# Four-bit gate and up weights kept bare, with a rescale of the partial sum in PSUM between scale groups, in a fused gated block on one Trainium2 core

## The chip, the core and the metric

One core of a Trainium2 chip runs the whole kernel. Its engines are TensorE (PE, matrix products into PSUM), VectorE (DVE), ScalarE (ACT), GpSimd (POOL) and SyncE (SP, which issues the DMAs); each works through its own list of instructions in order and waits on semaphores that the others raise. The metric is the device time of one execution, in microseconds (us), as the median of several runs.

## The reference, cut to what matters

Two residual blocks follow each other on x of 16 x 256 x 512. The first is a mixing of a context by long convolutions, 32 heads of 8 channels each; the second a gated feed-forward layer whose weights are four-bit numbers with one scale for each group of 128 inputs and each output.

```
x = x + tanh(g_xattn) * mix(ctx, ctx, layernorm(x), ssm_kernel, D, head_dim=8)
x = x + tanh(g_ffn)   * ffn(layernorm(x), ...)

mix:  kv[i,j,h,l] = k[h,i,l] * v[h,j,l]                 # all 64 pairs of a head's channels
      y = causal convolution of kv with ssm_kernel[h]   # length 512, done by FFT in the reference
      out[j,h,l] = sum_i (y + kv * D[h])[i,j,h,l] * q[h,i,l]

ffn:  w_gu = LUT[nibbles] * scales[input // 128, output]     # LUT: 0, 0.5, 1, 1.5, 2, 3, 4, 6 and negatives
      gate, up = x @ w_gu.T  (512 -> 2 x 1408)
      h = silu(gate) * up
      y = h @ w_down.T       (1408 -> 512; same kind of weights, 11 scale groups)
      ffn = y / rms(y)
```

## The kernel before

**Work.** A head has 128 rows (16 batches x 8 channels) of 512. Its convolution is a product with Toeplitz blocks: 4 output blocks n = 0 to 3, block n needing n + 1 input blocks, so `conv` issues 6, 12, 18 and 24 matmuls of 288 columns. Values that need more than half precision are carried as a high and a low f16 part, and a product is then three matmuls: high x high, high x low, low x high. Heads go in groups of four (`QUAD`); a group's 128 x 4 = 512 rows are then the columns of the feed-forward part, which runs one group behind. The first and the last group have two heads, so 256 columns; seven have four.

**Feed-forward.** Gate and up are 11 tiles each (22 in all) of 128 outputs. A tile sums over 4 input blocks of 128 (which are the scale groups), three matmuls for each: 12 matmuls into one PSUM bank (`products`, L515 to L521). There are four banks for these, `gate0`, `up0`, `gate1`, `up1`. ScalarE takes silu of a gate bank (`silu`), VectorE multiplies it by the up bank (`make_h`), ScalarE rounds that to f16 (`h_high`), VectorE takes the rest (`h_low`). The down product then runs in three parts for each of the group's four row tiles (`down`), ScalarE squares and sums (`square_y`), GpSimd makes the factor, and VectorE adds the result to x (`finish`), which SyncE stores.

**Heads.** For each head: VectorE takes the largest value of the context and the moments of x (`stats`); ScalarE scales the context (`scale_c`) and normalises x (`make_q`); TensorE turns both (`turn_c`, `turn_q`), and ScalarE copies them out of PSUM (`take_c`, `take_q`). GpSimd multiplies the channel pairs (`pairs`), ScalarE rounds them (`pairs_high`), GpSimd takes the rest (`pairs_low`). After each `conv`, VectorE's `weigh` multiplies the convolved pairs by q into `z` (three products, `SLOTS_Z` = 9 slots of 64 in all, L809, L812, L817) and sums the slots (L823). After the fourth, TensorE turns the sums back (`turn_out`), VectorE adds them to x and takes moments (`add_attention`), ScalarE normalises (`normalise`), TensorE turns again (`turn_x`), and ScalarE and VectorE write the two f16 parts that the feed-forward part reads.

**Order.** It is written out by hand. A group has 36 units t; the table `SLOTS` says which stages of the heads fall in which unit, seven units to a head: a convolution in units 0, 2, 4 and 6 of the seven, turns in 1 and 3, `stats` in 5. Every engine's `one_group` walks the units and emits its share. The feed-forward work of the group before is laid beside it: units 0 to 21 hold one gate or up tile each, 22 to 33 the down parts. Silu falls in odd units, `make_h` and `h_high` in even ones from 2, `h_low` in odd ones from 3. Groups 2 to 7 run in a loop, two to a pass; the first two and the last lie outside it.

**Weights.** They are unpacked by VectorE in the lead-in, in four batches for gate and up and three for down (`gate_weights`, `down_weights`, `unpack`), and multiplied there by their scales, which go from SBUF to DRAM and are spread from there over the partitions (`spread_gate_scales`). `w_gu` holds a high and a low part.

Of the kernel before, what the change touches and what calls it, by code (L numbers as in the profile page):

```python
# [33 lines left out]
AX_X = mybir.AxisListType.X  # L34
RMAX = bass.bass_isa.ReduceOp.max
# [17 lines left out]
SLOTS_Z = 9  # L53
# [4 lines left out]
DOWN_PARTS = (range(0, 4), range(4, 8), range(8, IC))  # L58
TB = 2
# [4 lines left out]
for _q in range(QUAD):  # L64
# [7 lines left out]
    SLOTS[_b + 6] += [("conv", _q, 3)]  # L72
    if _q:
        SLOTS[_b + 3] += [("turn_out", _q - 1)]
        SLOTS[_b + 6] += [("turn_x", _q - 1)]
SLOTS[30] += [("turn_out", QUAD - 1)]
SLOTS[33] += [("turn_x", QUAD - 1)]
# [14 lines left out]
def gate_words(batch):  # L92

    first, count = GATE_BATCHES[batch]
    return TB * first * 2 * P // 4, TB * count * 2 * P // 4
# [52 lines left out]
def flamingo_block(nc, x, ctx, g_xattn, g_ffn, taps, skip, gu_packed, gu_scales, dn_packed, dn_scales,  # L148
                   identity, out):
    with ExitStack() as es:  # L150
# [6 lines left out]
        def sem(name):  # L157
# [4 lines left out]
        gu_rows = nc.dram_tensor("gu_rows", [2, LB, 2 * INNER], F16, kind="Internal").ap()  # L162
# [3 lines left out]
        w_gu = sb("w_gu", [P, 2, LB, 2 * INNER], F16)  # L166
# [13 lines left out]
        z = sb("z", [P, 2, 2, SLOTS_Z * HALF], F32)  # L180
# [17 lines left out]
        scales = sb("scales", [P, (GU + IC) * LB], F16)  # L198
        scale_parts = sb("scale_parts", [P, 4, (GU + IC) * LB], F32)
        scale16 = sb("scale16", [P, 2, (GU + IC) * LB], F16)  # L200
# [5 lines left out]
        GW = TB * 2 * INNER // 4  # L206
        DW = DB * L // 4
        packed_gu = x1[:, 1].rearrange("p q l -> p (q l)").bitcast(I32)[:, 0:GW]
        packed_dn = square[:, :, :].rearrange("p a l -> p (a l)").bitcast(I32)[:, 0:DW]

        VW = TB * MAX_COLS // 4
        x_words = xn_cols[:, 1].rearrange("p a c s -> p (a c s)").bitcast(I32)
        unpacked = x_words[:, 0:4 * VW]
        early_rows = x1[:, 0].rearrange("p q l -> p (q l)").bitcast(I32)
        late_rows = x1[:, 1].rearrange("p q l -> p (q l)").bitcast(I32)
        sizes = [early_rows[:, 0:VW], late_rows[:, GW:GW + VW]]
        signs = [early_rows[:, VW:2 * VW], x_words[:, 4 * VW:5 * VW]]
        h_flat = h[:, :, :, :].rearrange("p a c s -> p (a c s)")
        gu_scale = h_flat[:, 0:2 * TB * 2 * INNER].rearrange("p (a t o) -> p a t o", a=2, t=TB)
# [6 lines left out]
         GATE_S, H_S, INV, INV2, EPS3) = range(18)  # L226
# [5 lines left out]
        y_bank = pair_bank[1]  # L232
# [18 lines left out]
        gu_spread = [sem(f"gu_spread{n}") for n in range(len(GATE_BATCHES))]  # L251
# [75 lines left out]
        def _(sp):  # L327
# [259 lines left out]
        def _(act):  # L587
# [508 lines left out]
```

## Time and profile before

| | us |
|---|---|
| median of 3 runs | 1100.26 (1100.02 to 1100.30) |
| the profiled execution | 1101.33 |
| its span, first to last instruction | 1099.5 |
| TensorE busy | 997.6 (91%) |
| VectorE busy | 804.4 (73%) |
| GpSimd busy | 422.5 (38%) |
| ScalarE busy | 352.1 (32%) |
| mean granted TensorE clock | 0.971 |

Busy time is a share of the whole span, but the span has parts that differ: a lead-in in which weights are unpacked and the first heads run, the loop with its even periods, and an end. So the profile is read by stretches: busy time of each engine in a window, then single instructions in the order of time with what each waited for. In the 40 slices of the page TensorE stands at 0 to 5 tenths in the first five and at 8 or 9 in nearly all others.

### The profile page before, as it was taken

What the parts mean: (1) busy time and instruction counts of PE and PEld (TensorE: products, weight loads), DVE (VectorE), ACT (ScalarE), POOL (GpSimd) and SP (SyncE); (2) the same over time, 40 slices, a digit from 0 to 9 for tenths busy, and PEclk for the clock granted to TensorE, in tenths of its full rate; (3) what the DMA queues carried; (4) which work ended last, traced back from release to release, by engine and by line L of the source; (5) the groups of instructions that cost most, each with busy time, mean ns of one, the idle gap of its engine ahead of it and who ended that gap; (6) DMA issues with size and microseconds to landing.
All of it is one profiled execution on the core that took longest, in us unless ns stands there. A gap on an engine that the chain in (4) does not pass through costs nothing.

```text
span 1099.5 us, 16452 instructions
## 1 busy us (share of the span) xinstructions
PE 997.6 (91%) x5864; PEld 589.5 (54%) x5864; DVE 804.4 (73%) x1339; ACT 352.1 (32%) x586; POOL 422.5 (38%) x487
## 2 busy tenths in 40 slices
PE   0244598999999999999999999999999999999997
PEld 0123477555555555455555555555555555555484
DVE  4999999688866897488856897488857897575121
ACT  2202343333323433234333333234323343312121
POOL 3514454335354444235344444334434444400100
PEclk9956799999999999999999999999999999999999
DMA  4513011020101111110001111110101110100000
GB/s 119 114 41 74 20 40 30 21 58 30 30 21 48 30 30 39 53 37 29 30 20 48 31 32 36 60 30 29 30 26 57 32 32 19 39 1 1 20 20 19
DMA packets 29449, 40.56 MB, mean 37 GB/s; under 512 B 4856, under 2 KB 16760, under 8 KB 29368
## 3 DMA queue, kind: packets, MB, share of 16 engines
q1 hardware_dynamic: 29368, 39.47, 13.1%
q8 instruction: 52, 0.85, 0.3%
q14 instruction: 29, 0.24, 0.1%
HBM read 30.92 MB, written 8.54 MB: 36 GB/s over the span
## 4 chain that ended last, share of the span: by engine, by line
PE 83%; DVE 11%; issue 3%; DMA 1%; SPq 1%; POOL 0%; ACT 0%; DVEq 0%; ACTq 0%; POOLq 0%
PE conv L511 19%; PE up L520 6%; PE up L521 6%; PE up L519 6%; PE gate L519 6%; PE gate L520 6%; PE gate L521 6%; PE up L559 3%; PE up L558 3%; PE gate L558 3%; PE gate L559 3%; PE up L557 3%; PE gate L557 3%; PE turn_b L463 2%; PE turn_a L463 2%
## 5 line engine op out<-in xcount | busy, mean ns | idle before, releaser
L511 PE MATMUL conv<-pair_hi,t_in 128*128 128x288 f16 x1280 | 239.2, 295 | 44.3 <-DVE z L817 36.0
L823 DVE TENSOR_REDUCE o_cols<-z 128x128 f32<-128x1152 f32 x128 | 275.9, 2156 | 4.4
L290 POOL TENSOR_TENSOR pair<-c_cols 128x1024 f32<-128x1024 f32 x64 | 144.0, 2249 | 239.0 <-ACT c_cols L606 239.0
L511 PEld LDWEIGHTS conv<-pair_hi,t_in 128*128 128x128 f16 x1280 | 126.7, 100 | 103.9 <-DVE z L817 41.9
L809 DVE TENSOR_TENSOR z<-conv,q_cols 128x512 f32<-128x512 f32 x128 | 88.0, 687 | 104.3 <-PE conv L511 98.6
L298 POOL TENSOR_TENSOR pair_lo<-pair,pair_hi 128x1152 f16<-128x1152 f32 x64 | 153.9, 2423 | 4.4 <-ACT pair_hi L622 4.4
L519 PE MATMUL up<-xn_cols,w_gu 128*128 128x512 f16 (+1 forms) x396 | 141.3, 357 | 0.0
L520 PE MATMUL up<-xn_cols,w_gu 128*128 128x512 f16 (+1 forms) x396 | 141.3, 357 | 0.0
L521 PE MATMUL up<-xn_cols,w_gu 128*128 128x512 f16 (+1 forms) x396 | 141.3, 357 | 0.0
L519 PE MATMUL gate<-xn_cols,w_gu 128*128 128x512 f16 (+1 forms) x396 | 140.7, 355 | 0.3 <-DVE x L870 0.3
L520 PE MATMUL gate<-xn_cols,w_gu 128*128 128x512 f16 (+1 forms) x396 | 140.7, 355 | 0.0
L521 PE MATMUL gate<-xn_cols,w_gu 128*128 128x512 f16 (+1 forms) x396 | 140.7, 355 | 0.0
L511 PE MATMUL conv<-pair_lo,t_in 128*128 128x288 f16 x640 | 135.2, 294 | 0.0
L651 ACT ACTIVATE h<-h 128x512 f16<-128x512 f32 (+1 forms) x99 | 57.5, 581 | 221.8 <-DVE h L859 221.8
L865 DVE TENSOR_TENSOR h<-h 128x512 f16<-128x512 f32 (+1 forms) x99 | 83.7, 846 | 19.7 <-ACT h L651 19.7
L645 ACT ACTIVATE silu_g<-gate,const 128x512 f32<-128x512 f32 (+1 forms) x99 | 63.0, 636 | 105.9 <-PE gate L521 105.9
L622 ACT ACTIVATE pair_hi<-pair 128x1152 f16<-128x1152 f32 x64 | 74.5, 1164 | 55.0 <-POOL pair L292 55.0
L859 DVE SCALAR_TENSOR_TENSOR h<-up,const,silu_g 128x512 f32<-128x512 f32 (+1 forms) x99 | 67.9, 686 | 24.1 <-PE up L521 21.9
L723 POOL TENSOR_TENSOR head_small<-head_small,const 128x1 f32<-128x1 f32 x32 | 20.5, 640 | 141.3 <-DVE head_small L843 141.1
L511 PEld LDWEIGHTS conv<-pair_lo,t_in 128*128 128x128 f16 x640 | 64.4, 101 | 18.0
L812 DVE TENSOR_TENSOR z<-conv,q_cols 128x384 f32<-128x384 f32 x128 | 70.1, 548 | 0.0
L557 PE MATMUL gate<-w_dn,h 128*128 128x512 f16 x176 | 66.7, 379 | 0.0
(118 smaller groups left out, 1400.4 us busy)
## 6 DMA issues: line engine op xcount, KB each, us to landing
c_in<-ctx SPq DMA_DIRECT2D x64, 128.0 KB
x_in<-x SPq DMA_DIRECT2D x64, 128.0 KB
t_in<-toeplitz_taps SPq DMA_DIRECT2D x32, 256.0 KB, 3.3
out<-x SPq DMA_DIRECT2D x64, 128.0 KB
h<-gu_rows SPq DMA_DIRECT2D x6, 384.0 KB, 8.8
h<-dn_rows SPq DMA_DIRECT2D x4, 320.0 KB, 5.7
x<-gu_packed SPq DMA_DIRECT2D x1, 704.0 KB, 4.2
h<-gu_rows SPq DMA_DIRECT2D x2, 256.0 KB, 12.3
```

The lines of the kernel that those rows point to most:

```text
L290: eng.tensor_tensor(pair32[:, g, 0:4 * HALF].rearrange("p g (d c) -> p g d c", d=4), spread(first, 0, 4), spread(first, 8, 4), ALU.mult).t ...
L298: eng.tensor_tensor(pair_lo[:, q % 2, g, :], pair32[:, g, :], pair_hi[:, q % 2, g, :], ALU.subtract).then_inc(pairs_lo, 1)
L511: mm = pe.matmul(conv_bank[:, half, 0:PAIRS], w, m[:, q % 2, 2 * b + half, :], start=(b == 0 and part == 0 and m is pair_hi), stop=(b == n ...
L519: pe.matmul(bank, sta(0), mov(0), start=(k == 0), stop=False)
L520: pe.matmul(bank, sta(0), mov(1), start=False, stop=False)
L521: mm = pe.matmul(bank, sta(1), mov(0), start=False, stop=(k == len(steps) - 1))
L557: pe.matmul(bank, h[:, 0, c, rows], w_dn[:, 0, c, :], start=(c == 0), stop=False)
L622: act.activation(pair_hi[:, q % 2, 4 * n:4 * n + 4, :], pair32[:, 4 * n:4 * n + 4, :], ACT.Copy).then_inc(pairs_hi, 1)
L809: dve.tensor_tensor(spread(terms[:, :, 0:HALF], HALF + 8, 4), spread(y, HALF, 4), spread(ql, 0, 4), ALU.mult).then_inc(z_filled, 1)
L812: dve.tensor_tensor(spread(terms[:, :, 5 * HALF:6 * HALF], HALF, 3), spread(conv_bank[:, :, HALF:2 * HALF], HALF, 3), spread(q_cols[:, q % ...
L823: dve.tensor_reduce(o_cols[:, q % 2, n, :].rearrange("p (g c) -> p g c", g=2), terms.rearrange("p g (s c) -> p g c s", s=SLOTS_Z), AX_X, A ...
L865: dve.tensor_tensor(h[:, 1, u, cols], h32[:, u % 2, cols], h[:, 0, u, cols], ALU.subtract).then_inc(h_lo, 1)
```

## The change

- `w_gu` holds the bare four-bit values in one f16 part. A gate or up tile goes in four steps, one for each scale group, of two matmuls (values x high, values x low). Between steps ScalarE multiplies the bank in place by the ratio of this group's scale to the next one's (`rescale`, a column of `step_scale`); the last scale is applied by silu and by `make_h`.
- Steps of four tiles interleave: block m holds step 3 of tile m - 3, step 2 of tile m - 2, step 1 of tile m - 1 and step 0 of tile m (`steps_of`). There are 25 blocks instead of 22 tiles, and the down parts begin beside the last three (`DOWN_AT`); they use three banks instead of two.
- `make_h` moves to odd units from 5, `h_high` and `h_low` to even units from 6; on ScalarE the stages of the heads come ahead of the feed-forward work of a unit, `normalise` goes one unit later ("norm"), `scale_c` and `make_q` one unit later ("rows").
- The products of `weigh` go into pairs: `z` has five slots of 64 pairs, a product writes every second word, and the sum runs over pairs and slots (1280 elements instead of 1152; one half-slot stays zero).
- The scales of gate and up need no trip through DRAM; the packed bytes lie twice in SBUF (1408 KB loaded instead of 704), and a batch of `gate_weights` is seven instructions. SyncE's first loads are in another order.

The core of the diff:

```diff
+def steps_of(block):
+    return [(block - k, k) for k in range(LB - 1, -1, -1) if 0 <= block - k < GU]
-            def products(bank, steps):
-                for k, (sta, mov) in enumerate(steps):
-                    pe.matmul(bank, sta(0), mov(0), start=(k == 0), stop=False)
-                    pe.matmul(bank, sta(0), mov(1), start=False, stop=False)
-                    mm = pe.matmul(bank, sta(1), mov(0), start=False, stop=(k == len(steps) - 1))
+            def gate_up_step(grp, tile, k):
+                u, up = tile // 2, tile % 2
...
+                if k > 0:
+                    pe.wait_ge(step_scaled, grp.n * PER_GROUP + SCALED[tile, k - 1])
...
                 elif u > 1 and up:
                     pe.wait_ge(h_ready, f + u - 1)
                 elif u > 1:
                     pe.wait_ge(silu_done, f + u - 1)
+                bank = pair_bank[u % 2][up][:, grp.columns()]
+                w = w_gu[:, k, tile * P:(tile + 1) * P]
+                pe.matmul(bank, w, xn_cols[:, grp.parity, 0, k, grp.columns()], start=(k == 0), stop=False,
+                          skip_group_check=(k > 0))
+                mm = pe.matmul(bank, w, xn_cols[:, grp.parity, 1, k, grp.columns()], start=False, stop=True,
+                               skip_group_check=(k > 0))
+                if k < LB - 1:
+                    mm.then_inc(step_done, 1)
...
+            def rescale(grp, tile, k):
+                u, up = tile // 2, tile % 2
...
+                act.wait_ge(step_done, grp.n * PER_GROUP + SCALED[tile, k])
+                bank = pair_bank[u % 2][up][:, grp.columns()]
+                act.activation(bank, bank, ACT.Copy,
+                               scale=step_scale[:, k, up * IC + u:up * IC + u + 1]).then_inc(step_scaled, 1)
...
-                terms = z[:, n % 2]
-                dve.tensor_tensor(spread(terms[:, :, 0:HALF], HALF + 8, 4), spread(y, HALF, 4), spread(ql, 0, 4),
+                first, second = z[:, n % 2, :, :, 0], z[:, n % 2, :, :, 1]
+                dve.tensor_tensor(spread(first[:, :, 0:HALF], 2 * (HALF + 8), 4), spread(y, HALF, 4), spread(ql, 0, 4),
                                   ALU.mult).then_inc(z_filled, 1)
...
                 dve.tensor_reduce(o_cols[:, q % 2, n, :].rearrange("p (g c) -> p g c", g=2),
-                                  terms.rearrange("p g (s c) -> p g c s", s=SLOTS_Z), AX_X,
+                                  z[:, n % 2].rearrange("p g (s c) w -> p g c s w", s=SLOTS_Z), AX_XY,
                                   ALU.add).then_inc(o_ready, 1)
...
+                dve.tensor_scalar(words[64:P], words[64:P], 4, None, ALU.logical_shift_right).then_inc(bits_done, 1)
+                dve.wait_ge(bits_done, bits[0] + 1)
+                dve.tensor_scalar(size, words, 0x07070707, None, ALU.bitwise_and).then_inc(bits_done, 1)
+                dve.tensor_scalar(sign, words, 3, 0x40404040, ALU.logical_shift_left,
+                                  ALU.bitwise_and).then_inc(bits_done, 1)
+                dve.wait_ge(bits_done, bits[0] + 3)
+                dve.tensor_tensor(size, size, sign, ALU.bitwise_or).then_inc(bits_done, 1)
+                dve.wait_ge(bits_done, bits[0] + 4)
+                for late in range(2):
...
+                dve.tensor_scalar(w_gu[:, :, cols], w_gu[:, :, cols], 2.0 ** 14, None, ALU.mult).then_inc(w_scaled, 1)
...
-                        if u % 2 == 0 and 2 <= u <= 2 * IC:
-                            make_h(grp.prev(), u // 2 - 1)
-                        if u % 2 == 1 and 3 <= u <= 2 * IC + 1:
-                            h_low(grp.prev(), (u - 3) // 2)
+                        if 5 <= u <= 2 * IC + 3 and u % 2 == 1:
+                            make_h(grp.prev(), (u - 5) // 2)
+                        if 6 <= u <= 2 * IC + 4 and u % 2 == 0:
+                            h_low(grp.prev(), (u - 6) // 2)
```

Two places show how the order moves, both in the loop, where the group's third head begins (units 14 and 15). The first is ScalarE: `h` is `h_high`, `c_cols` is `take_c`, `silu_g` is `silu`, and a bank written from itself and `step_scale` is a rescale. Before:

```order
L651 ACTIVATE h<-h 128x512
L644 REGISTER_ALU
L645 ACTIVATE silu_g<-gate,const 128x512
L145 REGISTER_ALU
L605 ACTIVATE c_cols<-turn_a 128x8x64
L606 ACTIVATE c_cols<-turn_a 128x8x32
```

And now:

```order
L678 ACTIVATE h<-h 128x512
L670 REGISTER_ALU
L672 ACTIVATE gate<-gate,step_scale 128x512
L670 REGISTER_ALU
L672 ACTIVATE up<-up,step_scale 128x512
L670 REGISTER_ALU
L672 ACTIVATE gate<-gate,step_scale 128x512
L169 REGISTER_ALU
L624 ACTIVATE c_cols<-turn_a 128x8x64
L625 ACTIVATE c_cols<-turn_a 128x8x32
L661 REGISTER_ALU
L662 ACTIVATE silu_g<-gate,step_scale 128x512
```

Three rescales now stand between the `h_high` of unit 14 and the `take_c` of unit 15, and silu follows `take_c` instead of leading it. The second place is VectorE at the same units: `xn_cols` is the low part of the normalised rows, `h` from `up` is `make_h`, `h` from `h` is `h_low`, and `z` and `o_cols` are the weigh. Before:

```order
L848 TENSOR_TENSOR xn_cols<-turn_b,xn_cols 128x4x128
L856 REGISTER_ALU
L859 SCALAR_TENSOR_TENSOR h<-up,const,silu_g 128x512
L801 ISA
L145 ISA
L804 REGISTER_ALU
L809 TENSOR_TENSOR z<-conv,q_cols 128x2x4x64
L812 TENSOR_TENSOR z<-conv,q_cols 128x2x192
L817 TENSOR_TENSOR z<-conv,q_cols 128x2x64
L821 ISA
L823 TENSOR_REDUCE o_cols<-z 128x128
L865 TENSOR_TENSOR h<-h 128x512
```

And now:

```order
L896 TENSOR_TENSOR h<-h 128x512
L831 ISA
L169 ISA
L834 REGISTER_ALU
L839 TENSOR_TENSOR z<-conv,q_cols 128x2x4x64
L842 TENSOR_TENSOR z<-conv,q_cols 128x2x192
L847 TENSOR_TENSOR z<-conv,q_cols 128x2x64
L851 ISA
L853 TENSOR_REDUCE o_cols<-z 128x128
L886 REGISTER_ALU
L889 SCALAR_TENSOR_TENSOR h<-up,step_scale,silu_g 128x512
```

`make_h` stood ahead of the weigh and `h_low` behind it; now `h_low` stands ahead of the weigh and `make_h` behind it.

## Rows read from the trace of the kernel before

**Rows 1.** The page's chain that ended last, by engine.

```profile
PE 83%; DVE 11%; issue 3%; DMA 1%; SPq 1%; POOL 0%; ACT 0%; DVEq 0%; ACTq 0%; POOLq 0%
```

**Rows 2.** Busy time by window: length, each engine's busy time (instructions), clock, DMA, GB/s.

```profile
20.00:62.00 42.00, 7.53 (x30) 4.84 (x30) 34.42 (x40) 10.15 (x15) 23.88 (x19) 0.89 0.50 106
140.00:181.50 41.50, 35.98 (x297) 29.38 (x296) 40.50 (x74) 18.35 (x34) 24.02 (x24) 0.97 0.14 39
213.76:335.61 121.85, 121.85 (x702) 69.54 (x701) 93.13 (x150) 42.95 (x70) 52.12 (x60) 1.00 0.12 35
361.97:389.19 27.22, 27.22 (x162) 15.92 (x161) 22.40 (x38) 10.93 (x17) 12.59 (x12) 1.00 0.12 33
```

**Rows 3.** Timeline, one gate tile and behind it: start, length, instruction, idle before.

```profile
458.55 0.38 PE L519 MATMUL gate<-xn_cols,w_gu 128*128 128x512 f16 x1
...
460.92 0.38 PE L521 MATMUL gate<-xn_cols,w_gu 128*128 128x512 f16 x1
...
461.34 0.69 ACT L645 ACTIVATE silu_g<-gate,const 128x512 f32<-128x512 f32 x1 [3.06 <-PE gate L521]
...
461.92 0.59 ACT L605 ACTIVATE c_cols<-turn_a 128x512 f32<-128x512 f32 x1
```

**Rows 4.** Groups by shape, ScalarE: count, busy us, mean ns, idle before.

```profile
L645 ACT ACTIVATE silu_g<-gate,const 128x512 f32<-128x512 f32 x77 | 52.7, 684 | 101.2 <-PE gate L521 101.2
L651 ACT ACTIVATE h<-h 128x512 f16<-128x512 f32 x77 | 48.4, 628 | 187.7 <-DVE h L859 187.7
L628 ACT ACTIVATE xn_rows<-x,head_small 128x512 f32<-128x512 f32 x32 | 27.4, 856 | 94.9 <-POOL head_small L725 94.9
L599 ACT ACTIVATE q_rows<-x_in,head_small 128x512 f32<-128x512 f32 x32 | 26.1, 816 | 28.6 <-POOL head_small L706 28.6
...
L645 ACT ACTIVATE silu_g<-gate,const 128x256 f32<-128x256 f32 x22 | 10.3, 469 | 4.7 <-PE gate L521 4.7
```

**Rows 5.** Groups by shape, VectorE's two large reductions.

```profile
L823 DVE TENSOR_REDUCE o_cols<-z 128x128 f32<-128x1152 f32 x128 | 275.9, 2156 | 4.4
...
L780 DVE TENSOR_REDUCE head_small<-c_in 128x1 f32<-128x512 f32 x32 | 21.6, 676 | 4.1 <-DMA c_in<-ctx 4.1
```

**Rows 6.** Timeline of VectorE, one weigh with make_h behind it, in the loop.

```profile
369.83 0.69 DVE L809 TENSOR_TENSOR z<-conv,q_cols 128x512 f32<-128x512 f32 x1 [0.82 <-PE conv L511]
...
371.21 2.20 DVE L823 TENSOR_REDUCE o_cols<-z 128x128 f32<-128x1152 f32 x1
373.33 0.74 DVE L859 SCALAR_TENSOR_TENSOR h<-up,const,silu_g 128x512 f32<-128x512 f32 x1
373.99 0.74 DVE L834 SCALAR_TENSOR_TENSOR x<-turn_a,head_small,x_in 128x512 f32<-128x512 f32 x1
```

**Rows 7.** Timeline of VectorE, the lead-in, and where a pass of the loop begins.

```profile
17.11 0.36 DVE L889 TENSOR_SCALAR x<-x 128x384 int32<-128x384 int32 x1
...
27.69 7.61 DVE L923 TENSOR_TENSOR w_gu<-xn_cols,h 128x3072 f16<-128x3072 f16 x2 [7.40 <-DMA h<-gu_rows]
...
41.90 0.68 DVE L780 TENSOR_REDUCE head_small<-c_in 128x1 f32<-128x512 f32 x1
...
47.12 2.30 DVE L889 TENSOR_SCALAR x<-x 128x384 int32<-128x384 int32 x1
...
62.51 0.68 DVE L809 TENSOR_TENSOR z<-conv,q_cols 128x512 f32<-128x512 f32 x1
...
73.72 0.27 DVE L889 TENSOR_SCALAR x<-x 128x256 int32<-128x256 int32 x1
...
78.39 0.68 DVE L809 TENSOR_TENSOR z<-conv,q_cols 128x512 f32<-128x512 f32 x1
...
463.15 0.69 DVE L809 TENSOR_TENSOR z<-conv,q_cols 128x512 f32<-128x512 f32 x1 [2.85 <-issue]
```

**Rows 8.** Chain of waits in time order, the last feed's first and last matmul.

```profile
1052.41 0.28 PE gate L519
...
1092.81 0.23 PE up L559
```

More of the change, by code:

```diff
@@ L536, in gate_or_up @@
                     pe.wait_ge(silu_done, f + u - 1)
-                o = (2 * u + up) * P
-                steps = [(lambda part, b=b: w_gu[:, part, b, o:o + P],
-                          lambda part, b=b: xn_cols[:, grp.parity, part, b, grp.columns()]) for b in range(LB)]
-                products(pair_bank[u % 2][up][:, grp.columns()], steps).then_inc(up_done if up else gate_done, 1)
+                bank = pair_bank[u % 2][up][:, grp.columns()]
[6 more added lines that the diff above has]
+                    mm.then_inc(step_done, 1)
+                elif up:
+                    mm.then_inc(up_done, 1)
+                else:
+                    mm.then_inc(gate_done, 1)
             def down(grp, s, part):
@@ L576, in one_group @@
                             turn_x(grp, q)
[L577 to L580 removed]
+                    if tiles and 0 <= u < BLOCKS:
+                        for tile, k in steps_of(u):
+                            gate_up_step(grp.prev(), tile, k)
+                    if tiles and u in DOWN_AT and DOWN_AT[u][0] < len(tiles):
+                        place, part = DOWN_AT[u]
+                        down(grp.prev(), tiles[place], part)
             pe.wait_ge(ident_in, 16)
@@ L676, in one_group @@
                             x_high(grp, q)
+                        elif stage == "norm":
+                            normalise(grp, q)
+                        elif stage == "rows":
+                            scale_c(grp, q)
+                            make_q(grp, q)
+                    if tiles and 6 <= u <= 2 * IC + 4 and u % 2 == 0:
+                        h_high(grp.prev(), (u - 6) // 2)
+                    if tiles and SQUARE_AT.get(u, QUAD) < len(tiles):
+                        square_y(grp.prev(), tiles[SQUARE_AT[u]])
+                    if tiles and 0 <= u < BLOCKS:
+                        for tile, k in steps_of(u):
+                            if k < LB - 1:
+                                rescale(grp.prev(), tile, k)
+                            elif tile % 2 == 0:
+                                silu(grp.prev(), tile // 2)
                     for stage, q, *n in grp.stages(t):
@@ L914, in gate_weights @@
                 else:
[L915 to L924 removed]
+                    dve.wait_ge(w_scaled, batch)
```

229 lines of the change are left out of this document (113 added, 116 removed).

## The prediction, written before the changed kernel was run

> **What bounds the kernel now.** I read the chain of waits first: 83% of the chain that ended last is TensorE, 11% VectorE [rows 1]. Then the windows, a stretch at a time: a full group (four heads, and the feed-forward part of the four before) takes 121.85 us, and TensorE is busy in all of it, at a granted clock of 1.00, that is 2.4 GHz; VectorE has 93.13 us of work in it, ScalarE 42.95, GpSimd 52.12 [rows 2]. There are six such periods in a row (the loop), then one with two heads and a full feed. Ahead of them lies a lead-in of 213.8 us in which VectorE sets the pace (34.42 of 42.00 us, 40.50 of 41.50 us [rows 2]); behind them one feed of 256 columns alone, 1052.41 to 1093.04 us [rows 8].
>
> One head's seven units (the stretch between two first convolutions) take 27.22 us, with VectorE at 22.40 and ScalarE at 10.93 [rows 2]. So before the change ScalarE has 16 us to spare in each, VectorE 5.
>
> **Part 1, matmuls.** Gate and up drop one product of three: 22 tiles x 4 groups = 88 fewer per group. Twelve of them start at 458.55 to 460.92, so 2.37/11 = 0.2155 us each [rows 3]; 88 x 0.2155 = 18.96 us. TensorE's work is then 102.9 us a group, if it never waits. It lies wholly on the path in the six periods.
>
> **Part 2, rescales.** 66 a group are added to ScalarE: PSUM to PSUM, 512 columns, scale from a column. No row shows that. Nearest is silu, which reads PSUM with a column's scale: 684 ns, 469 at 256 columns [rows 4]. Back to back ScalarE starts the next instruction 0.58 us after a silu (461.34, 461.92 [rows 3]), 0.11 less than it lasts. From below: a copy of 512 columns, 628 ns [rows 4], less 0.11, 0.52. From above: the whole of a silu plus the hand-over seen there (the matmul ends at 460.92 + 0.38 = 461.30, silu starts at 461.34 [rows 3]), and a longer write, 0.9. I take 0.55, by the silu row. Per seven units: 21 x 0.55 = 11.6 us on top of 10.93 of busy time, less some 0.1 us of overlap for each of the old 17: 20.9 us in all. TensorE has 27.22 - 7 x 4 x 0.2155 = 21.2 us there. So the spare time of ScalarE is gone, and it is in the chain four times per tile: step, rescale, step. A step's rescale is free to start 0.16 + 0.04 us after its last issue, and takes 0.6; the next step of that tile is three steps, 1.29 us, later, plus what convolutions lie between.
>
> **Part 3, the weighing.** Reduce: 1152 elements at 256-byte steps take 2156 ns; 512 side by side take 676 [rows 5]. With 0.15 fixed that is 1.74 and 1.03 ns an element. Pairs make it 1280: from 1.47 (side by side) to 2.4 us (no gain). I take 1.5: two of three hops go. The three products now write every second word. The only row with such a step is ScalarE's xn_rows, which reads at 8 bytes: 856 ns against 816 for q_rows [rows 4]. So 0 to +0.7 us per weigh (0.7 is all 1024 elements at the reduce's 1.74); I take 0. A weigh then holds VectorE 1.38 (369.83 to 371.21) + 1.45, against 1.38 + 2.12 [rows 6].
>
> Here the Trainium skill speaks against the change: Vector Engine (DVE) Microarchitecture Reference, section Measured stream behaviour on trn2, says that a port keeps full rate only on runs of two adjacent words from an 8-byte boundary, and about 1.7 ns a column where the destination hops. The reduce's 1.74 ns agrees; for the products it would add the 0.7 us. Advanced Engine Details and Errata, section SBUF Cachelines, asks only for two hits in a 16-byte line, which an 8-byte step gives; by it the products cost nothing more.
>
> **Part 4, the order.** This decides. Silu falls in odd units, make_h in odd units from 5, h_high and h_low in even ones from 6, and VectorE's h_low stands ahead of the weigh of its unit. TensorE's last step of an odd block needs that unit's make_h. In the head that starts at unit 14 the weighs are in even units too. Followed with the durations above, from TensorE's end of block 13 at 0: ScalarE is through its rescales at 1.5, h_high at 2.1, h_low at 2.7; only then comes the weigh of the convolution that ended at 0.74, to 5.55; make_h (0.66 [rows 6]) to 6.25. Block 14 ends at 2.55, unit 15's turn and three steps at 4.3; its last step waits for 6.3: 2.0 us lost. In TensorE's queue convolution 1 and the whole of unit 16 stand behind that step; behind a rescale that waits on ScalarE stand the next rescales and then take_c, on which GpSimd's pairs wait. In units 16 to 18 ScalarE has take_q, two pair_hi and the norm besides nine rescales, so it is late: unit 19, which has no convolution, begins 1.5 us late and loses 2.2 more on its make_h; unit 21 loses 2.3 on the weigh ahead of it. Units 14 to 20 thus take 21.2 + 8.2 = 29.4 us; the head at unit 7, whose weighs lie behind make_h, 21.2 + 2.9; units 0 to 7 lose 4.0 (conv 1 is now reached 2.9 us into the group, and VectorE is held by the last finish till then). Sum 15.1: 102.9 + 15.1 = 118. The loop's turn adds: VectorE begins 2.85 us late there [rows 7], on some periods with conv 1 waiting for it; 1 us a group. 119 against 121.85: 2.9 us saved, of 19.
>
> **Part 5, the lead-in.** Removed from VectorE: the wait of 7.40 us for the spread scales and the two products that follow (7.61 us for the first pair), with half of each unpacking. The four batches take 18.2 us (17.11 to 27.69 + 7.61 = 35.30), 6.6 (to 41.90), 15.4 (47.12 to 62.51) and 4.7 (73.72 to 78.39) [rows 7]. Seven instructions a batch remain, 768 words at about twice the 0.36 us of 384: 4.2 us; but beside GpSimd's pairs such a one took 2.30 us [rows 7], and that is how the second and third will meet them: 4.2, 10, 12 and 2.9. The weigh at 78.39 then starts near 62. From there to group 1 eight weighs gain 0.65 each, but partly on waits for TensorE: 18 us in all. Group 1 is VectorE's in its first half: 16 x 0.65, less what TensorE takes over at the end: 8.
>
> **Part 6, the end.** The seventh full feed has two heads: 8 saved (7.8 at unit 14 by the same walk; after that ScalarE's 2.2 us a unit stands against 2.59 before, and some is lost where downs begin). The last feed has 256 columns: three rescales at 0.375 and half a silu and h_high make 1.47 us a unit, against 12 x 0.108 = 1.3 of TensorE; 22 units and part of the downs hidden: 3 us longer.
>
> **Sum.** 18 + 8 + 6 x 2.9 + 8 - 3 = 48.4. The profiled execution took 1101.33 us (span 1099.5); the median of the runs is 1100.26, 1.07 lower. 1101.33 - 48.4 = 1052.9, as a median 1052.
>
> **Rivals.** (A) TensorE stays the bound. For it: no engine's work reaches 102.9 us in a group (ScalarE about 82, VectorE 83), and a wait early in a group may be made up by slack later. Against it: the steps are in order on every engine, and 66 of ScalarE's 88 instructions for a feed now hand a bank straight back to TensorE. With no wait at all a group saves 19, full feeds 7 x 19 = 133, lead-in and group 1 26: 1101.33 - 159 + 3 = 945; with half of the waits 1101.33 - 26 - 6 x 10.5 - 11 + 3 = 1004. Chance 0.24 for anything under 1015.
>
> (B) The products pay for their 8-byte steps: +0.7 us a weigh, all the reduce gained. Then the make_h waits grow by it: about 5 us a group, so each of the six is 2 longer than before; lead-in 12, group 1 2, seventh feed 5: 1101.33 - 12 - 2 + 12 - 5 + 3 = 1097. That is also what the skill's page on the DVE gives. Against it the 40 ns of xn_rows, which is another engine's read. Chance 0.12.
>
> (C) ScalarE becomes the bound, and the kernel slower. Units 0 to 24 hold 66 rescales and 33.6 us of other ScalarE work (11 silu and 9 h_high, 11, and 3.6 heads at 6.3, which is 10.93 less its silu and h_high); units 25 to 33 hold 27.2 of TensorE (96 down products, two convolutions, three turns). At 1.0 us a rescale: 66 + 33.6 + 27.2 + 2 = 129, 7 longer x 6 = 42, last feed 10 longer, lead-in and group 1 shrink to 22: 1131. It decides from about 0.95 us. For it: each rescale waits for its own step, reads and writes one PSUM bank and counts its wait in a register in the loop. Against it: silu, with the same read and the same kind of scale, takes 0.684 [rows 4]. Chance 0.08.
>
> The forecast, most of the matmul gain lost to waits of TensorE on make_h and rescales, has 0.56, with 1015 to 1080 as its own range: half or a quarter more of the 15 us either way, and 12 to 25 for the lead-in. A measurement of this kernel tells about 0.2% from no change. Under the forecast and A it is faster; B straddles (0.07 faster, 0.03 same, 0.02 slower); C is slower. Faster 0.87, same 0.03, slower 0.10. The range, 980 to 1098, leaves out the better half of A and C.
>
> **What would show it.** Right: the group's period in the loop near 119 us with TensorE's waits, which were absent, named after VectorE's make_h (h) and ScalarE's rescale; ScalarE near 80 us busy a group; rescales at 0.6 to 0.7 us; reduce near 1.5; products unchanged at 0.69, 0.55, 0.28; the first w_gu written before 25 us. Wrong: a period under 108 with TensorE unbroken (A), a product of 512 elements above 0.9 us (B), rescales above 0.9 (C), or a granted clock under 1.00 in the loop, which the waits could bring: it is 0.89 in 20 to 62 us, where TensorE is busy 7.53 of 42 us [rows 2]; I reckon with none, since 35.98 of 41.50 us busy still has 0.97.

## The result, and the profile after

The changed kernel takes 1112.63 us (median of 4 runs, 1106.73 to 1114.98) against 1100.14 for the kernel before beside it: a ratio of 1.0106, 95% interval 1.0065 to 1.0146. It is slower by 1%; 1052 us was forecast. The profiled execution took 1111.39 us, its span 1109.6.

From the starts of TensorE's matmuls in both traces (the first convolution of a group, the first matmul of the last feed):

| stretch, us | before | after | measured | forecast |
|---|---|---|---|---|
| up to group 1 | 117.61 | 101.70 | -15.9 | -18 |
| group 1 | 95.98 | 107.49 | **+11.5** | **-8** |
| six periods (groups 2 to 7) | 733.0 | 752.6 | **+19.6** | **-17.4** |
| the two-head group with a full feed | 102.79 | 94.90 | -7.9 | -8 |
| last feed | 43.28 | 45.99 | +2.7 | +3 |
| sum | | | +10.0 | -48.4 |

Three rows of five came as forecast, within 2.1 us. The whole miss is in two: group 1 and the six periods.

The chain that ended last answers to [rows 1]:

```profile
PE 37%; issue 21%; DVE 19%; ACT 13%; POOL 8%; DVEq 1%; DMA 0%; ACTq 0%; SPq 0%; POOLq 0%
```

TensorE had 83% of it and has 37; the rest goes round through the other engines. The windows answer to [rows 2] (length, busy time of PE, PEld, DVE, ACT and POOL with instructions, granted clock, DMA share, GB/s): a stretch of the lead-in, group 1, one period of the loop, and in it about the seven units of the second head. The last row is group 1 of the kernel before.

```profile
20.00:62.00 42.00, 13.63 (x72) 8.97 (x72) 33.97 (x47) 10.65 (x16) 27.21 (x23) 0.84 0.08 24
101.70:209.19 107.49, 83.93 (x547) 55.78 (x546) 79.97 (x152) 61.18 (x132) 47.97 (x50) 0.90 0.08 23
712.11:838.03 125.92, 109.91 (x612) 60.36 (x613) 86.36 (x150) 79.77 (x136) 52.63 (x60) 0.97 0.12 34
738.65:765.48 26.83, 24.22 (x138) 13.65 (x137) 22.41 (x39) 23.32 (x40) 12.19 (x12) 0.94 0.12 33
...
117.61:213.59 95.98, 85.38 (x635) 64.47 (x634) 85.61 (x153) 37.65 (x66) 48.78 (x51) 0.95 0.10 28
```

TensorE has 88 matmuls fewer a period (612 from the start of one period to the next, against 700 before), is busy 109.91 of 125.92 us, and no engine is full: the period is set by engines that wait for each other. Its clock, 1.00 before in such a period, is 0.97 here; in group 1 it is 0.90, against 0.95 before. The groups by shape (count, busy us, mean ns, idle before) answer to [rows 4, 5]:

```profile
L853 DVE TENSOR_REDUCE o_cols<-z 128x128 f32<-128x1280 f32 x128 | 190.2, 1486 | 4.4
L672 ACT ACTIVATE gate<-gate,step_scale 128x512 f32<-128x512 f32 x231 | 157.4, 681 | 40.1 <-PE gate L548 40.0
L896 DVE TENSOR_TENSOR h<-h 128x512 f16<-128x512 f32 x77 | 96.9, 1259 | 131.3 <-ACT h L678 131.3
L839 DVE TENSOR_TENSOR z<-conv,q_cols 128x512 f32<-128x512 f32 x128 | 87.8, 686 | 70.0 <-PE conv L520 64.5 <-issue 5.4
L842 DVE TENSOR_TENSOR z<-conv,q_cols 128x384 f32<-128x384 f32 x128 | 70.1, 548 | 0.0
L847 DVE TENSOR_TENSOR z<-conv,q_cols 128x128 f32<-128x128 f32 x128 | 35.9, 280 | 0.0
L672 ACT ACTIVATE gate<-gate,step_scale 128x256 f32<-128x256 f32 x66 | 32.6, 494 | 3.8 <-PE gate L548 3.5
```

Every single cost is near its forecast (reduce 1486 ns, rescale 681, products 686, 548 and 280), but one: `h_low` (L896). The same row of the kernel before reads:

```profile
L865 DVE TENSOR_TENSOR h<-h 128x512 f16<-128x512 f32 x77 | 72.3, 939 | 12.9 <-ACT h L651 12.9
```

It lasted 939 ns and lasts 1259, and VectorE's idle time ahead of it went from 12.9 us to 131.3. In one period (712.11 to 838.03; who waited for whom, us in total, times, longest):

```profile
DVE h L896 <- ACT h L678: 17.5, 9, 5.1
...
PE up L546 <- DVE h L889: 7.1, 6, 2.5
...
PE conv L520 <- DVE z L847: 3.5, 3, 1.5
...
PE gate L548 <- issue: 1.8, 1, 1.8
PE up L546 <- ACT up L672: 1.7, 1, 1.7
...
PE gate L546 <- ACT gate L672: 1.2, 3, 0.6
```

The timeline of all engines in units 14 to 17, and of the next such step, shows what the wait is part of (start, length, instruction, idle before):

```profile
764.07 0.69 DVE L896 TENSOR_TENSOR h<-h 128x512 f16<-128x512 f32 x1 [0.43 <-ACT h L678]
...
767.46 0.74 DVE L889 SCALAR_TENSOR_TENSOR h<-up,step_scale,silu_g 128x512 f32<-128x512 f32 x1
...
768.26 0.39 PE L546 MATMUL up<-xn_cols,w_gu 128*128 128x512 f16 x1 [1.77 <-DVE h L889]
...
768.90 0.66 ACT L672 ACTIVATE up<-up,step_scale 128x512 f32<-128x512 f32 x1 [0.66 <-PE up L548]
769.31 2.24 POOL L318 TENSOR_TENSOR pair<-c_cols 128x1024 f32<-128x1024 f32 x1
769.49 0.62 ACT L678 ACTIVATE h<-h 128x512 f16<-128x512 f32 x1
...
769.93 0.41 PE L520 MATMUL conv<-pair_hi,t_in 128*128 128x288 f16 x2
...
770.14 1.96 DVE L896 TENSOR_TENSOR h<-h 128x512 f16<-128x512 f32 x1 [1.94 <-ACT h L678]
...
772.02 0.68 DVE L839 TENSOR_TENSOR z<-conv,q_cols 128x512 f32<-128x512 f32 x1
...
773.40 1.49 DVE L853 TENSOR_REDUCE o_cols<-z 128x128 f32<-128x1280 f32 x1
...
774.80 0.74 DVE L889 SCALAR_TENSOR_TENSOR h<-up,step_scale,silu_g 128x512 f32<-128x512 f32 x1
...
775.60 0.39 PE L546 MATMUL up<-xn_cols,w_gu 128*128 128x512 f16 x1 [1.37 <-DVE h L889]
...
779.87 1.36 DVE L896 TENSOR_TENSOR h<-h 128x512 f16<-128x512 f32 x1 [2.41 <-ACT h L678]
...
784.73 0.39 PE L546 MATMUL up<-xn_cols,w_gu 128*128 128x512 f16 x1 [2.54 <-DVE h L889]
```

This is a ring. `make_h` (767.46) frees the up bank; TensorE starts the step that waited 1.77 us for it, at 768.26; a rescale waits for that step (768.90); `h_high` stands behind the rescale (769.49); `h_low` waits for `h_high` (770.14); the weigh, whose convolution's last matmuls had been issued from 769.93 on, stands behind `h_low` (772.02); the next `make_h` stands behind the weigh (774.80), and TensorE's next such step starts at 775.60. One turn is 775.60 - 768.26 = 7.34 us for two units. TensorE stands still in it for 1.37. Both the wait of `h_low` for `h_high` (1.94 us) and its length count in the turn: it lasted 1.96 us here and 1.36 at 779.87, where the one at 764.07 took 0.69. With 0.69 at 770.14 the stall of 1.37 would be about 0.1 us (an estimate from these rows); the stall of 1.77 came behind an `h_low` of 0.69, and of the 2.54 at 784.73 the greater length can explain at most 0.67.

Behind some of TensorE's waits the clock falls (a wait that comes before the first fall, and windows of 2 us, in the same period):

```profile
753.33 0.39 PE L546 MATMUL up<-xn_cols,w_gu 128*128 128x512 f16 x1 [1.66 <-ACT up L672]
...
754.11:756.11 2.00, 2.00 (x8) 0.76 (x7) 1.11 (x1) 2.00 (x5) 1.75 (x1) 0.71 0.00 0
756.11:758.11 2.00, 2.00 (x10) 1.23 (x9) 1.97 (x9) 0.57 (x1) 0.00 (x0) 0.50 0.00 0
...
784.11:786.11 2.00, 1.38 (x8) 0.86 (x9) 1.97 (x6) 0.66 (x1) 0.00 (x0) 0.89 0.00 0
786.11:788.11 2.00, 2.00 (x10) 1.25 (x9) 0.35 (x5) 1.11 (x2) 1.09 (x4) 0.50 0.04 8
```

0.50 is 1.2 GHz. The first stretch comes 1.6 us after a wait of 1.66 us for a rescale (to 753.33), the second 0.9 us after one of 2.54 for `make_h` (to 784.73). Not every wait is followed by one: none came behind the 1.77 us to 768.26.

Adding up the spacing of all matmuls splits a period. "Unbroken" is their number by the spacing that each kind has where nothing interrupts it (0.2158 us for 512 columns, 0.1225 for 288); "listed" are the waits of the view above; "short" are waits that the view doesn't list and the end of a matmul that each listed one leaves out (0.38 long against a spacing of 0.2158, so 0.16); "half clock" is what matmuls at twice the spacing cost. Means over the six periods of the profiled execution, us, with group 1 beside them (e9's profiled execution is the fastest of its five):

| kernel | period | unbroken | listed | short | half clock | group 1 |
|---|---|---|---|---|---|---|
| before | 122.17 | 121.8 | 0.2 | 0.2 | 0 | 95.98 |
| forecast | 119 | 102.9 | 16.1 | | 0 | 88 |
| after | 125.44 | 102.8 | 15.2 | 4.0 | 3.4 | 107.49 |
| e1 weigh behind make_h | 126.17 | 102.8 | 15.3 | 4.2 | 3.9 | 103.33 |
| e2 no rescale | 119.03 | 102.8 | 13.1 | 2.4 | 0.7 | 98.41 |
| e3 pairs on before | 122.17 | 121.8 | 0.2 | 0.2 | 0 | 88.55 |
| e6 three products | 128.77 | 121.8 | 5.4 | 1.6 | 0 | 106.28 |
| e7 h_low moved | 113.93 | 102.8 | 7.1 | 3.1 | 0.9 | 97.31 |
| e8 e7 and e1 | 115.67 | 102.8 | 9.2 | 2.8 | 0.9 | 97.66 |
| e9 e7, last feed split | 113.13 | 102.8 | 7.2 | 3.1 | 0 | 95.35 |
| e10 e7, no rescale | 111.88 | 102.8 | 6.8 | 1.9 | 0.4 | 94.13 |
| e11 e9, normalise later | 112.09 | 102.8 | 6.0 | 3.3 | 0 | 96.90 |

### The profile page after: what moved, and what is told of

Its sections match the earlier page's. It is cut to its first block, busy times and chain, and to the rows that moved or that the text cites. A ratio compares the mean times of both kernels' runs of the same rounds, so it can differ in the third digit from the quotient of the medians.

```text
span 1109.6 us, 16231 instructions
## 1 busy us (share of the span) xinstructions
PE 908.9 (82%) x5072; PEld 498.3 (45%) x5072; DVE 739.0 (67%) x1323; ACT 658.7 (59%) x1180; POOL 425.3 (38%) x487
## 4 chain that ended last, share of the span: by engine, by line
PE 37%; issue 21%; DVE 19%; ACT 13%; POOL 8%; DVEq 1%; DMA 0%; ACTq 0%; SPq 0%; POOLq 0%
PE conv L520 12%; POOL pair_lo L326 4%; ACT up L672 3%; DVE z L839 3%; ACT h L678 3%; PE up L576 3%; PE up L575 3%; PE up L574 3%; PE gate L574 3%; PE gate L576 3%; PE gate L575 3%; DVE h L889 2%; DVE z L842 2%; PE up L546 2%; ACT gate L672 2%
## 5 line engine op out<-in xcount | busy, mean ns | idle before, releaser
L896 DVE TENSOR_TENSOR h<-h 128x512 f16<-128x512 f32 (+1 forms) x99 | 113.2, 1143 | 170.7 <-ACT h L678 170.6
L672 ACT ACTIVATE gate<-gate,step_scale 128x512 f32<-128x512 f32 (+1 forms) x297 | 190.0, 640 | 43.9 <-PE gate L548 43.5
L672 ACT ACTIVATE up<-up,step_scale 128x512 f32<-128x512 f32 (+1 forms) x297 | 189.9, 639 | 28.1 <-PE up L548 28.0
L546 PE MATMUL up<-xn_cols,w_gu 128*128 128x512 f16 (+1 forms) x396 | 144.8, 366 | 71.3 <-DVE h L889 51.6
L853 DVE TENSOR_REDUCE o_cols<-z 128x128 f32<-128x1280 f32 x128 | 190.2, 1486 | 4.4
L546 PE MATMUL gate<-xn_cols,w_gu 128*128 128x512 f16 (+1 forms) x396 | 143.4, 362 | 13.9 <-ACT gate L672 13.4
L548 PE MATMUL gate<-xn_cols,w_gu 128*128 128x512 f16 (+1 forms) x396 | 142.7, 360 | 3.9 <-issue 3.9
L548 PE MATMUL up<-xn_cols,w_gu 128*128 128x512 f16 (+1 forms) x396 | 143.7, 363 | 0.0
L546 PEld LDWEIGHTS up<-xn_cols,w_gu 128*128 128x128 f16 x396 | 38.7, 98 | 149.5 <-DVE h L889 73.7
L662 ACT ACTIVATE silu_g<-gate,step_scale 128x512 f32<-128x512 f32 (+1 forms) x99 | 65.6, 663 | 46.7 <-PE gate L548 46.5
L546 PEld LDWEIGHTS gate<-xn_cols,w_gu 128*128 128x128 f16 x396 | 38.7, 98 | 76.2 <-ACT gate L672 55.0
L889 DVE SCALAR_TENSOR_TENSOR h<-up,step_scale,silu_g 128x512 f32<-128x512 f32 (+1 forms) x99 | 67.8, 685 | 4.5 <-PE up L548 4.5
```

The source lines that it names most:

```text
L546: pe.matmul(bank, w, xn_cols[:, grp.parity, 0, k, grp.columns()], start=(k == 0), stop=False, skip_group_check=(k > 0))
L548: mm = pe.matmul(bank, w, xn_cols[:, grp.parity, 1, k, grp.columns()], start=False, stop=True, skip_group_check=(k > 0))
L672: act.activation(bank, bank, ACT.Copy, scale=step_scale[:, k, up * IC + u:up * IC + u + 1]).then_inc(step_scaled, 1)
L853: dve.tensor_reduce(o_cols[:, q % 2, n, :].rearrange("p (g c) -> p g c", g=2), z[:, n % 2].rearrange("p g (s c) w -> p g c s w", s=SLOTS_Z ...
L889: dve.scalar_tensor_tensor(h32[:, u % 2, cols], pair_bank[u % 2][1][:, cols], step_scale[:, LB - 1, IC + u:IC + u + 1], silu_g[:, u % 2, c ...
L896: dve.tensor_tensor(h[:, 1, u, cols], h32[:, u % 2, cols], h[:, 0, u, cols], ALU.subtract).then_inc(h_lo, 1)
```

## The experiments

**e1, the weigh behind make_h.** VectorE, `one_group`:

```diff
+                        for q, n in late:
+                            weigh(grp, q, n)
+                        late = []
...
-                        if stage == "conv":
+                        if stage == "conv" and tiles and 4 <= u <= 2 * IC and u % 2 == 0:
+                            late.append((q, n[0]))
+                        elif stage == "conv":
                             weigh(grp, q, n[0])
```

> The changed kernel, but on VectorE the weigh of an even unit (4 to 22) stands behind the next unit's make_h instead of ahead of it. Theory O (order): most of TensorE's 7.1 us of waiting a group on make_h (h) lies in units 14 to 20, where the weighs fall in even units; with them behind, those waits go to about 1 us, and the two stretches at half clock that follow the long waits go too. Period in the loop 125.4 - 6 - 2 = about 117; the whole near 1060 us. Theory S (ScalarE): the rescales hand the banks back late whatever VectorE does; the waits move to ScalarE's rescale (up, gate) and the period stays above 122, the whole above 1090. A wait of the next convolution for the later weigh (conv for z) would show as more than the 3.5 us a group of now.

1109.04 us, ratio 1.0062 (1.0036 to 1.0087). Theory O missed; the period and the whole lie where S had them, but the waits did not move to rescales as S says. They moved to the weigh, which the expectation named as the other way it could go. One period, 710.77 to 837.58:

```profile
PE conv L520 <- DVE z L847: 7.6, 4, 4.4
PE gate L546 <- ACT gate L672: 2.8, 2, 2.2
...
PE up L546 <- DVE h L889: 1.5, 3, 0.6
```

TensorE's wait on `make_h` went from 7.1 to 1.5 as theory O says, but the wait on the weigh rose from 3.5 to 7.6, so the period stayed. Whichever of the two stands first, the other is late. That suggests that what delays both lies ahead of them; e7 tests it. VectorE still waited 17.2 us at `h_low`.

**e2, no rescale.** `step_scaled` isn't waited for, ScalarE takes only silu; the sums carry the last scale alone.

```diff
                 if k > 0:
-                    pe.wait_ge(step_scaled, grp.n * PER_GROUP + SCALED[tile, k - 1])
+                    pass
...
-                            if k < LB - 1:
-                                rescale(grp.prev(), tile, k)
-                            elif tile % 2 == 0:
+                            if k == LB - 1 and tile % 2 == 0:
```

> The changed kernel without any rescale: ScalarE doesn't multiply between steps and TensorE doesn't wait for it, so the sums carry only the last group's scale. Theory O: VectorE's order is as it was, so TensorE still waits 6 to 8 us a group on make_h and 3 on the weigh (z); only the waits on rescales (3 us), part of their small remainders (1.5 us) and the clock's loss (3.4 us) can go: period 116 to 120, the whole 1055 to 1085. Theory S: with ScalarE back to some 35 us a group, h_high and take_c are early, VectorE runs ahead, and the waits on make_h go as well: period under 110, the whole under 1025. Under both, the group behind the lead-in, 107.5 us, gets shorter; if rescales made it longer than the 96.0 of before, it goes to about 90.

1048.53 us, ratio 0.953 (0.9512 to 0.9548); period 119.03, where O had put it. The whole is below O's range: O named no gain in the last feed, which falls from 46.0 to 35.2. Group 1 is 98.4, not about 90. Even with 66 of ScalarE's instructions gone, a period takes 16.2 us more than its matmuls. So the rescales alone are not the main cause.

**e3, the pairs alone, on the kernel before.** `SLOTS_Z` 5, products into pairs, the sum over pairs, as in the change.

> The kernel before with the weigh's pairs alone (five slots of 64 pairs). TensorE sets the loop there, so its period stays at 122 us. Where VectorE sets the pace (the lead-in, 117.6 us, and the group behind it, 96.0 us) each weigh is 0.67 us shorter: 8 weighs and 16 weighs, at most 16 us, and a wait for TensorE takes some of it. Theory: lead-in 4 shorter, the next group 4 to 8 shorter, the whole near 1090. Rival: VectorE's gain falls wholly on waits for TensorE and GpSimd, the whole stays within 3 us of 1100.

1090.57 us, ratio 0.9903 (0.9886 to 0.9919), near where the theory has it: 2.1 us off the lead-in (4 expected), 7.4 off group 1, nothing in the loop. The weigh's part alone thus makes the kernel 1% faster, and the rest of the change lost more than the 1% that the whole lost.

**e6, three products again.** The second product of a step is added twice.

```diff
+                pe.matmul(bank, w, xn_cols[:, grp.parity, 1, k, grp.columns()], start=False, stop=False,
+                          skip_group_check=(k > 0))
```

> The changed kernel with a third matmul in each step again (the second product is added twice), so TensorE's work a group is 121.9 us as before, and all else is as changed. Theory O: three steps take 1.94 us instead of 1.29, so the waits on make_h shrink by 0.65 us each but don't go: period 121.9 + about 10 = 130 to 133, the whole 1140 to 1160. Theory S with slack (the waits come only from steps that are too short for ScalarE): the waits vanish, the clock stays at 1.00, and the period is 122 to 124, the whole within 15 us of 1100. What the period gains over 125.4 is what 19 us of matmuls are still worth in this order.

1141.04 us, ratio 1.0359 (1.0342 to 1.0376). Period 128.77, a little under O's range, the whole in it. One period:

```profile
723.41:853.73 130.32, 123.28 (x701) 68.89 (x701) 86.82 (x150) 82.66 (x136) 52.52 (x60) 1.00 0.11 33
```

This period is the longest of the six. 19.0 us of matmuls lengthen the mean period by 3.3: the rest goes into waits that are there anyway, and of the 3.4 us at half clock nothing is left. With before's amount of TensorE work, the new order and its rescales cost 6.6 us a period more than the old kernel.

**e7, h_low moved** to the end of the odd unit, behind the weigh (and `make_h` waits on `h_lo` for its buffer in place of `h_hi`):

```diff
-                        if 6 <= u <= 2 * IC + 4 and u % 2 == 0:
-                            h_low(grp.prev(), (u - 6) // 2)
+                        if u == 2 * IC + 4:
+                            h_low(grp.prev(), IC - 1)
...
+                    if tiles and 7 <= u <= 2 * IC + 3 and u % 2 == 1:
+                        h_low(grp.prev(), (u - 7) // 2)
```

> The changed kernel, but h_low of a tile stands at the end of the odd unit after its make_h, behind that unit's weigh, instead of at the head of the even unit, ahead of the weigh (the last one stays in unit 26). In the changed kernel VectorE waits 17.5 us a group at h_low for ScalarE's h_high, and with the weigh behind the next make_h (e1) it still waited 17.2 there, and TensorE waited on the weigh instead. Theory H (h_low holds VectorE): that wait falls under 3 us, the weigh starts when its convolution ends, TensorE's waits on make_h and on the weigh fall from 11 to about 4 a group, at least one of the two half-clock stretches goes: period 112 to 116, the whole 1020 to 1045. Theory S (ScalarE's rescales set the pace): the waits turn up at rescales (up, gate) or stay at make_h; period above 120, the whole above 1075.

1032.9 us, ratio 0.9376 (0.9356 to 0.9396): theory H, in all its numbers. One period, 655.06 to 769.52:

```profile
PE gate L546 <- ACT gate L672: 2.4, 3, 1.5
PE conv L520 <- DVE z L847: 2.0, 1, 2.0
...
PE up L546 <- ACT up L672: 1.7, 1, 1.7
...
PE up L546 <- DVE h L889: 0.8, 1, 0.8
```

No wait of VectorE for `h_high` is left in it, TensorE's on `make_h` is 0.8 of 7.1, and the half-clock stretches go from 12 in six periods to 3. Moving one VectorE instruction takes 11.5 us off each period, 2.5 of them from the clock, and 10.2 off group 1. The number of instructions is the same, and `h_low` still lasts 1179 ns on average (L896 with 512 columns). The move takes both `h_low`'s wait and its length out of the weigh's way; no run tells the two apart.

**e8, both moves.**

> Both moves: h_low at the end of the odd unit, and the weigh of an even unit behind the next make_h. Theory H: with h_low out of the way either order serves; the waits on make_h go wholly, those on the weigh (z) are 2 to 4 us a group; within 10 us of the kernel with h_low moved alone. If the weigh is too late for the next convolution all the same, the period stays above 120 with z at over 6 us.

1044.76 us, ratio 0.9488 (0.9472 to 0.9504), 11.9 us slower than e7, just past what H allowed. The wait on `make_h` is gone, as H has it, and that on the weigh is 3.7 us a period against 1.1 in e7: with `h_low` out of the way, to hold the weigh back only costs time.

**e9, the last feed split.** On e7, in the last feed alone, on VectorE (with a semaphore of its own):

```diff
+            def rescale_up(grp, tile, k):
+                u = tile // 2
+                dve.wait_ge(step_done, grp.n * PER_GROUP + SCALED[tile, k])
+                bank = pair_bank[u % 2][1][:, grp.columns()]
+                dve.tensor_scalar(bank, bank, step_scale[:, k, IC + u:IC + u + 1], None, ALU.mult).then_inc(step_scaled_v, 1)
```

> As the kernel with h_low moved alone, and in the last feed, which stands by itself with 256 columns, VectorE does the rescales of the up tiles, ScalarE those of the gate tiles. There a pair of units takes 2.86 us with six rescales on ScalarE in a row, 46.0 us for the feed against 35.2 without rescales. Theory S for this feed (ScalarE bound): a pair needs 2.0 us of ScalarE at most, less than 1.73 of TensorE plus its waits; the feed takes 37 to 40 us, the whole 6 to 9 us less than with h_low moved alone. Rival: the time lies in the hand-over from step to rescale to step, and a split leaves it at 44 or more.

1027.02 us, ratio 0.934 (0.9325 to 0.9356), 5.9 less than e7. The feed takes 42.3 us, 3.7 less than in e7 and between the two theories: ScalarE's load was part of it. With that load halved TensorE's listed waits on rescales there still come to 3.6 us, 2.3 of them on VectorE's. That the hand-over from step to rescale to step is the rest is not shown.

**e10, e7 without rescales.**

> The kernel with h_low moved (e7: period 113.9 us, the group behind the lead-in 97.3, last feed 46.0), without any rescale, as in e2 (119.2, 98.4, 35.2). If rescales and VectorE's order cost independently, the rescales' 6.2 us a group of e2 comes off again: period 107 to 109, last feed 35, the whole 975 to 990. If they are two names for one wait, less than 3 us comes off and the period stays above 111. The group behind the lead-in: by the theory that it is held by ScalarE's and VectorE's turns in one ring it goes under 92 (with its pairs alone the kernel before had 88.6 there); if it stays at 95 or more, something else holds it.

997.68 us, ratio 0.9059 (0.9035 to 0.9082). Period 111.88: only 2.05 us come off, where the same removal took 6.4 off the changed kernel. That is the case of two names for one wait: most of what the rescales cost there, they cost through `h_high` and `h_low` in the ring. TensorE's waits in one period, 643.61 to 756.57:

```profile
PE up L546 <- DVE h L887: 3.7, 5, 1.6
...
PE conv L520 <- DVE z L845: 1.5, 2, 0.8
```

In place of the 4.1 us a period that TensorE waits on rescales in e7, it waits longer on `make_h` and the weigh: 5.7 us together, 2.0 in e7 (means of six). A period is still 9.1 us longer than its matmuls. Group 1 at 94.13 decides nothing; it stays 5.6 us above e3's, with TensorE's waits mostly on `make_h` (8.3) and the weigh (5.9).

**e11, normalise one unit later**, on e9: `SLOTS[_b + 5]` instead of `SLOTS[_b + 4]` for "norm".

> The kernel with h_low moved and the last feed split (e9, 1027.0 us), and normalise of a head one unit later on ScalarE, out of the units where ScalarE runs without a pause (three rescales, h_high, silu, two pair_hi, take_q and normalise from 685 to 694 us in e7) and TensorE waits 1.7 and 1.5 us a group on a rescale. Theory S there (ScalarE's load in those units): these two waits shrink by 0.5 to 0.8 us each, 1 to 2 us a group, the whole 1012 to 1021. Rival: the wait only moves to turn_x, which needs normalise one unit later, and the whole stays within 4 us of 1027.

1016.07 us, ratio 0.9224 (0.9207 to 0.924), in theory S's range; waits on rescales go from 4.1 to 3.2 us a period, a little less than it asks. Of the 11 us below e9 much is the clock: four runs of e9 took 1026.93 to 1029.08 us at mean clocks of 0.962 to 0.972, and one, the profiled one, 1020.66 at 0.978, with no half clock in the loop. Against that one e11's profiled execution, also without, is 4.5 us shorter: 6.2 in the six periods, and group 1 is 1.5 longer. e11 is the fastest kernel here that computes the whole, and its four runs lie within 0.42 us.

## Why the prediction was wrong

Point by point:

- **What bounds it** was right: TensorE in the loop, VectorE ahead of it.
- **Part 1, matmuls.** Right: 102.8 us a period unbroken, for 102.9.
- **Part 2, rescales.** Right in size: 681 ns; within the range. ScalarE is busy 79.77 us a period ("about 82"). Rival C, which had a slower kernel (1131 us), needed 0.95 us a rescale: the time lies on its side, but not for its reason.
- **Part 3, the weighing.** Right: 1486 ns for 1.5 us, products unchanged. Rival B and the rule weighed there (Vector Engine (DVE) Microarchitecture Reference in the Trainium skill, section Measured stream behaviour on trn2) do not hold for these products, which write every second word: 686 ns, and 687 side by side. The 1.7 ns that the page gives stand there for hops of 4 KiB. The reduce over pairs agrees with the page (1.04 ns an element with the prediction's 0.15 us fixed), and the products with the rule of two hits in a line (Advanced Engine Details and Errata in the Trainium skill, section SBUF Cachelines).
- **Part 4, the order**, 119 us for 125.44. This step failed by size, and it was six times in the sum. The places were right: in units 14 to 21 TensorE waits 6.2 us on `make_h` and 1.5 on the weigh in the period shown, against 8.2. But the walk had TensorE lose 16.1 us a period, and it loses 22.6. (a) The waits are 19.2 of this (15.2 listed, 4.0 short; most of the short ones are the 0.16 us that each of some 16 listed waits leaves out). By stretches, from the starts of the convolutions, they are 4.5, 3.6 and 9.3 us for the heads at units 0, 7 and 14 and 1.9 behind, against 5.0 (with the loop's turn), 2.9, 8.2 (whose items add up to 8.0) and nothing. The walk gave `h_low` 0.6 us without naming a row; it lasts 1.26 on average, and it already lasted 0.94 in the kernel before. (b) The clock: 3.4 us a period, some 20 in six, a term set at nothing. The prediction named it as what would make it wrong and then reckoned with none, because a stretch of the lead-in with 35.98 of 41.50 us busy had 0.97 [rows 2]. Here 109.91 of 125.92 us, the same share, has 0.97 too, and 3% of a period is as much as the forecast gained in one.
- **Part 5.** The lead-in is right (15.9 for 18; the weigh put "near 62" starts at 64.22). Its four batches, put at 4.2, 10, 12 and 2.9 us, take 4.7, 6.8, 13.2 and 3.5; the 4.2 was a slip, as seven instructions at twice 0.36 us make 5.0. **Group 1 failed outright**: 8 us saved were forecast, 11.5 were lost. The prediction took the weighs' shorter work off VectorE's total, as if VectorE would stay busy. The pairs alone do take 7.4 us off this group (e3); it is the new order that loses them. In the changed group (101.70 to 209.19; waits)

```profile
DVE h L896 <- ACT h L678: 16.3, 9, 5.4
PE up L546 <- DVE h L889: 9.2, 6, 3.1
PE conv L520 <- DVE z L847: 7.6, 6, 1.8
PE up L546 <- ACT up L672: 5.7, 5, 1.8
```

  VectorE waits 16.3 us at `h_low` for `h_high`, and works only 5.6 us less (79.97 against 85.61). The same walk as in part 4 was not made for this group. Here TensorE has 69.8 us of unbroken work in 107.49, and loses 23.6 to listed waits, some 8 to the clock (some 4 before) and the rest to short waits. e7 gives back 10.2 of the 19.5 us that the forecast missed here by.
- **Part 6** was right in both terms; its first feed matmul of before starts at 1049.37, not at the chain's row of 1052.41, on which no term rests.

The miss between the two profiles, 58.4 us, is 37.0 in the six periods, 19.5 in group 1, 2.1 in the lead-in and -0.2 at the end. Rival A (1004 us with half of the waits) comes near once `h_low` is out of the way: e11 takes 1016.

The main cause is shown: `h_low`'s place by e7 (11.5 us a period from that alone), against e1 (the neighbour moved, nothing gained) and e2 (the rescales removed, 6.4 gained, of which e10 leaves 2.05). The size of the clock's part is counted from the spacing of the matmuls. That the waits bring it is argued: it comes behind waits, it is absent from the loop in the profiled executions of e6 and e11, where fewer waits are left, but also in that of e9, which has e7's. Runs of one program go with it (the changed kernel took 1106.73 us at a mean clock of 0.955 and 1114.98 at 0.946). No run changes the clock alone. What holds group 1 above 94 us in e7 to e11 stays open, and so does what keeps the period of e10 9.1 us above its matmuls.

## What to carry to other kernels

When a chain is cut into steps that go to and fro between engines, look for rings: follow each hand-over through the queue that it lands in, and take out whatever stands there and isn't needed for the next turn. A leftover that nobody waits for (`h_low`) belongs behind the work that others wait for, and its move was worth 11.5 us a period, more than half of what 88 matmuls take. Where waits are forecast for an engine that never waited, forecast its clock too, and walk the short groups apart from the long ones.

## What was not expected of the hardware

**VectorE's subtraction beside GpSimd.** `h_low` reads two tensors of SBUF. In the timeline above the one at 764.07, with GpSimd idle, took 0.69 us; the one at 770.14 took 1.96 and ended at 772.10, 0.55 us after GpSimd's `pair` had (769.31 + 2.24 = 771.55). In the whole changed kernel 36 of the 77 with 512 columns overlap an instruction of GpSimd and take 1904 ns on average, the other 41 take 692. `make_h` and the first product of a weigh, which read one operand from PSUM, show no such change (745 ns with GpSimd busy, 743 without; 686 in both cases). The Trainium skill has this: SBUF — State Buffer, section SBUF: two separate sides, says that a VectorE operation with two SBUF inputs and a GpSimd operation that reads SBUF take one pair of ports by an exclusive lock. These rows agree.

**The clock behind short waits.** TensorE fell to half clock behind waits of 1.66 and 2.54 us in a loop in which, before, it had not fallen once; with three products and 5.4 us of listed waits a period (e6) it did not fall there either. The same wait need not bring it each time: in e7 one of 1.67 or 1.68 us stands in each of the six periods (at 236.75 us in the first), and the clock fell behind two of them.

**Rescale on VectorE.** In place in PSUM, 256 columns, it takes about as long as on ScalarE (e9, last feed, by shape; ScalarE's took 494 ns on average in the changed kernel):

```profile
L910 DVE TENSOR_SCALAR up<-up,step_scale 128x256 f32<-128x256 f32 x33 | 15.7, 493 | 6.4 <-PE up L559 5.4
L683 ACT ACTIVATE gate<-gate,step_scale 128x256 f32<-128x256 f32 x33 | 14.7, 448 | 4.4 <-PE gate L559 4.2
```
